# Gated cross-attention and feed-forward layer: silu ahead of rounded h, GpSimd's input work behind the rounding, other orders at the border, end and first batch, biases loaded as rows

**Trace summary.** How to read it: one execution, slowest core, us unless ns; L and a number is a source line. 1 busy time by engine, 2 the same in 40 slices (tenths; PEclk the granted TensorE clock), 3 DMA queues, 4 the chain that set the end, 5 groups by cost and what they waited for, 6 DMA issues and landing times.

```text
span 1286.0 us, 29170 instructions
## 1 busy us (share of the span) xinstructions
PE 1243.1 (97%) x12579; PEld 978.0 (76%) x12579; DVE 779.4 (61%) x1326; ACT 543.0 (42%) x926; POOL 258.1 (20%) x239
## 2 busy tenths in 40 slices
PE   7999999999999999999999999999979999999987
PEld 6898989989898998889899888888644454444443
DVE  5155526536662752665375356535698888888884
ACT  4454454534334343433434343343444444444442
POOL 1011102101110110111111011112144334433431
PEclk9999999999999999999999999999999999999999
DMA  6335423332232323223232323252534443444432
GB/s 182 97 109 162 120 65 108 94 89 65 79 99 56 101 71 88 65 84 106 61 88 67 88 68 94 85 155 76 184 88 103 102 112 91 107 109 101 97 72 66
DMA packets 182458, 123.85 MB, mean 96 GB/s; under 512 B 123258, under 2 KB 148378, under 8 KB 182202
## 3 DMA queue, kind: packets, MB, share of 16 engines
q1 hardware_dynamic: 182330, 121.98, 34.7%
HBM read 79.87 MB, written 19.40 MB: 77 GB/s over the span
## 4 chain that ended last, share of the span: by engine, by line
PE 71%; DVE 21%; ACT 4%; issue 2%; DMA 1%; SPq 0%; ACTq 0%; POOL 0%; DVEq 0%
PE m_banks L1214 16%; PE m_banks L1215 15%; PE m_banks L1216 15%; PE bank L1315 7%; PE m_banks L1358 7%; DVE um L1038 4%; DVE u L1034 4%; PE bank L1291 3%; DVE hround L1025 3%; PE m_banks L1447 2%; PE bank L1331 2%; ACT sg L759 2%; DVE h L1014 2%; DVE bn L1000 1%; DVE hs L1015 1%
## 5 line engine op out<-in xcount | busy, mean ns | idle before, releaser
L1214 PE MATMUL m_banks<-ctxT_hi,wkT_hi 128*128 128x362 f32 x512 | 172.4, 337 | 1.7 <-DVE wkT_lo L893 1.2
L785 ACT ACTIVATE kT_qT<-m_banks,bias_col 128x361 f32<-128x361 f32 x128 | 71.9, 564 | 240.0 <-PE m_banks L1216 238.3
L1126 DVE SCALAR_TENSOR_TENSOR vones<-m_banks,maskT,bv_masked 128x512 f32<-128x512 f32 (+1 forms) x96 | 71.9, 749 | 163.8 <-PE m_banks L1216 163.8
L1215 PE MATMUL m_banks<-ctxT_lo,wkT_hi 128*128 128x362 f32 x512 | 168.7, 329 | 0.0
L1216 PE MATMUL m_banks<-ctxT_hi,wkT_lo 128*128 128x362 f32 x512 | 168.3, 329 | 0.0
L913 DVE TENSOR_TENSOR ctxT_lo<-bank,ctxT_hi 128x512 fp32r<-128x512 f32 (+1 forms) x95 | 62.7, 660 | 173.2 <-ACT ctxT_hi L685 173.0
L1214 PE MATMUL m_banks<-wvT_hi,ctxT_hi 128*128 128x512 f32 (+1 forms) x384 | 157.6, 410 | 0.0
L597 POOL TENSOR_TENSOR bv_masked<-bv_bc,maskT 128x1536 f32<-128x1536 f32 x32 | 89.8, 2808 | 326.0 <-DVE vones L1126 320.9
L1216 PE MATMUL m_banks<-wvT_hi,ctxT_lo 128*128 128x512 f32 (+1 forms) x384 | 151.2, 394 | 0.0
L1215 PE MATMUL m_banks<-wvT_lo,ctxT_hi 128*128 128x512 f32 (+1 forms) x384 | 151.2, 394 | 0.0
L1474 PE MATMUL m_banks<-wgvT,hT 128*128 128x512 bf16 x560 | 130.0, 381 | 21.5 <-DVE u L1034 21.5
(11 more groups left out here) (144 smaller groups left out, 2252.0 us busy)
## 6 DMA issues: line engine op xcount, KB each, us to landing
w_stage<-in_L_ffn_w_gv SPq DMA_DIRECT2D x32, 512.0 KB, 4.1
ctx_nat<-in_ctx SPq DMA_DIRECT2D x31, 512.0 KB, 5.0
w_stage<-in_L_ffn_w_out SPq DMA_DIRECT2D x16, 512.0 KB, 4.3
ctx_nat<-in_ctx SPq DMA_DIRECT2D x32, 210.0 KB, 5.3
attn_scratch<-attn_sb SPq DMA_DIRECT2D x32, 200.0 KB, 3.9
attn_in<-attn_scratch SPq DMA_DIRECT2D x25, 256.0 KB, 3.2
x_in<-in_x SPq DMA_DIRECT2D x25, 256.0 KB, 3.8
out_dram<-o_sb SPq DMA_DIRECT2D x25, 256.0 KB, 2.3
```

The lines of the kernel that those rows point to most:

```text
L785: nc.scalar.activation(kT[:, c, :], m_bank(("kt", r, c))[:, 0:SK], ACT.Identity, bias=bias_col[:, 1, c:c + 1]).then_inc(kt_ok, 1)
L1126: nc.vector.scalar_tensor_tensor(vones[0:n, j, HD:HD + NH * HD], m_bank(("v", r, j))[0:n, :], maskT[0:n, j, b:b + 1], bv_masked[0:n, j, :] ...
L1214: nc.tensor.matmul(out_, lh, rh, start=(k == 0), stop=False)
L1215: nc.tensor.matmul(out_, lh, rl, start=False, stop=False)
```

**Timings so far.**

| | us |
|---|---|
| time, median of 3 runs | 1289.47 (1288.4 to 1290.92) |
| profiled execution, its own time | 1287.79 |
| profiled execution, span | 1286.0 |
| PE (TensorE matmul) busy in the span | 1243.1 (97%) |
| DVE (VectorE) busy | 779.4 (61%) |
| ACT (ScalarE) busy | 543.0 (42%) |
| POOL (GpSimd) busy | 258.1 (20%) |

**Computes.**

```python
def reference(x, ctx_2048, mask_BxS2_ff1, g_xattn, g_ffn, ...):
    # x 32x100x512, ctx 32x361x512, all fp32; H=512, NH=16, HD=32, FD=64
    def _L0_xattn_ref(query, key, value, attention_mask, Wq, bq, Wk, bk, Wv, bv, Wqf, Wkf, Wo, bo):
        q = heads(query, Wq, bq, Sq)          # x @ W.T + b, split in heads
        k = heads(key, Wk, bk, Sk)
        v = heads(value, Wv, bv, Sk)
        q_prime = relu(einsum('bhnd,fd->bhnf', q, Wqf))
        k_prime = relu(einsum('bhnd,fd->bhnf', k, Wkf)) * attention_mask[:, None, :, None]
        kv = einsum('bhnf,bhne->bhfe', k_prime, v)
        qkv = einsum('bhmf,bhfe->bhme', q_prime, kv)
        qk_sum = einsum('bhmf,bhf->bhm', q_prime, sum(k_prime, axis=2))[..., None]
        out = qkv / (qk_sum + 1e-08)
        return out.transpose(0, 2, 1, 3).reshape(B, Sq, H) @ Wo.T + bo
    def _L0_ffn_ref(x, w_norm, w_gv, w_out):
        # act_quant: 8-bit rounding by the row's maximum; weight_quant: ternary
        h = x * rsqrt(mean(x * x, axis=-1, keepdims=True) + EPS) * w_norm
        value, gate = split(act_quant(h) @ weight_quant(w_gv).T, 2, axis=-1)   # 2048 each
        u = value * silu(gate)
        return x + act_quant(u) @ weight_quant(w_out).T
    x = x + tanh(g_xattn[0]) * _L0_xattn_ref(_layernorm(x), ctx_2048, ctx_2048, mask, ...)
    return x + tanh(g_ffn[0]) * _L0_ffn_ref(_layernorm(x), ...)
```

**Change tried.** ScalarE takes the first silu of tile i-1 (from turn 4 on its second too: one on each side of `h_bf16`) ahead of the rest of the turn, and VectorE takes the first product of tile i-1 before the output row of tile i-3. GpSimd starts `lo_part` and `x_part` of tile t+1 only when VectorE has finished rounding h of tile t. In the last turns the norm of tile 24 comes ahead of the gates of tile 22, and the gates of tiles 22, 23 and 24 follow each other. In the first batch the two biases, the two feature maps and the mask are loaded from ScalarE's queue, the biases as 8 rows that TensorE transposes, the maps once, and GpSimd copies them four times; q's weights are turned later and the next context tiles in another order. The diff is cut, and its indentation shortened.

```diff
--- before.py
+++ after.py
...
 mask_nat = recip[0:B, 0:SK]
-fmap_nat = attn_sb[0:FD].rearrange("p a c t -> p (a c t)")[:, 0:2 * P].rearrange("p (i d) -> p i d", i=2)
+fmap_nat = attn_sb[0:FD].rearrange("p a c t -> p (a c t)")[:, 0:2 * HD].rearrange("p (i d) -> p i d", i=2)
+fmap_4 = attn_sb[0:FD].rearrange("p a c t -> p (a c t)")[:, 3 * P:5 * P].rearrange("p (i d) -> p i d", i=2)
+bias_nat = attn_sb[0:2 * KC].rearrange("p a c t -> p (a c t)")[:, 2 * HD:2 * HD + P]
...
-        sp.dma_start(bias_col[:, 1, :], a["L0_xattn_bk"].rearrange("(c p) -> p c", p=P),
-                     allow_slow_non_contiguous=True).then_inc(small_ld, 16)
-        for i, n in enumerate(("L0_xattn_Wqf", "L0_xattn_Wkf")):
-            sp.dma_start(fmap_nat[:, i, :].rearrange("f (h d) -> f h d", h=HPC),
-                         a[n].rearrange("f (o d) -> f o d", o=1).to_broadcast((FD, HPC, HD))).then_inc(small_ld, 16)
-        sp.dma_start(mask_nat, a["mask_BxS2_ff1"]).then_inc(small_ld, 16)
         load_weight("v", wv_ld)
-        sp.dma_start(bias_col[:, 0, :], a["L0_xattn_bq"].rearrange("(c p) -> p c", p=P),
-                     allow_slow_non_contiguous=True).then_inc(small_ld, 16)
         load_weight("q", wq_ld)
...
+        sp.dma_start(gates[:, 0:1], a["g_xattn"].partition_broadcast(P)).then_inc(gates_ld, 16)
+        sp.dma_start(gates[:, 1:2], a["g_ffn"].partition_broadcast(P)).then_inc(gates_ld, 16)
...
-        for i in range(2, NTILE):
+        for i in range(2, NTILE - 1):
...
-            if 3 <= i < NTILE - 1:
+            if i >= 3:
                 store_tile(i - 3)
+        turn_h(NTILE - 1)
+        turn_u(NTILE - 3)
         turn_u(NTILE - 2)
         store_tile(NTILE - 4)
-        store_tile(NTILE - 3)
         turn_u(NTILE - 1)
-        store_tile(NTILE - 2)
-        store_tile(NTILE - 1)
+        for t in range(NTILE - 3, NTILE):
+            store_tile(t)
         sp.wait_ge(out_st, 16 * NTILE)
...
+        pool.wait_ge(small_ld, 16 * SMALL_LOADS)
+        pool.tensor_copy(fmap_4.rearrange("f i (h d) -> f i h d", h=HPC),
+                         fmap_nat.rearrange("f i (o d) -> f i o d", o=1).to_broadcast((FD, 2, HPC, HD))).then_inc(fmap_ok, 1)
...
             powers(t)
             if t + 1 < NTILE:
+                pool.wait_ge(ln, (t + 1) * LN_STEPS)
                 lo_part(t + 1)
                 x_part(t + 1)
...
-        for i in range(2, NTILE + 2):
-            if active(i, 2):
-                t = i - 2
-                pool.wait_ge(us_ok, t + 1)
-                if t:
-                    pool.wait_ge(uq_ok, 2 * t)
-                for w in range(2):
-                    half = slice(w * HID // 2, (w + 1) * HID // 2)
-                    pool.tensor_scalar(uround[:, half], u[:, half], us[:, 3:4], ROUND, ALU.mult, ALU.add
-                                       ).then_inc(uround_ok, 1)
-            if active(i, 0):
-                front(i)
+        def round_u(t):
+
+            pool.wait_ge(us_ok, t + 1)
+            if t:
+                pool.wait_ge(uq_ok, 2 * t)
+            for w in range(2):
+                half = slice(w * HID // 2, (w + 1) * HID // 2)
+                pool.tensor_scalar(uround[:, half], u[:, half], us[:, 3:4], ROUND, ALU.mult, ALU.add
+                                   ).then_inc(uround_ok, 1)
+
+        for i in range(2, NTILE - 1):
+            round_u(i - 2)
+            front(i)
+        front(NTILE - 1)
+        for t in range(NTILE - 3, NTILE):
+            round_u(t)
...
             act.wait_ge(line_ok, t + 1)
+            if t == NTILE - 1:
+                act.wait_ge(o_ok, t - UN + 1)
...
                     if opening and c == 0:
                         for m in range(2, KC):
                             setup_weight("k", m, m)
-                        act.wait_ge(small_ld, 16 * SMALL_LOADS)
-                    if opening and c == 2:
                         setup_small()
+                        act.wait_ge(setup_lo, KC + 1)
                     act.wait_ge(kt_mm, b * KC + c + 1)
                     nc.scalar.activation(kT[:, c, :], m_bank(("kt", r, c))[:, 0:SK], ACT.Identity,
...
+        for i, n in enumerate(("L0_xattn_bq", "L0_xattn_bk")):
+            act.dma_start(bias_nat[i * KC:(i + 1) * KC], a[n].rearrange("(c p) -> c p", p=P)).then_inc(small_ld, 16)
+        for i, n in enumerate(("L0_xattn_Wqf", "L0_xattn_Wkf")):
+            act.dma_start(fmap_nat[:, i, :], a[n]).then_inc(small_ld, 16)
+        act.dma_start(mask_nat, a["mask_BxS2_ff1"]).then_inc(small_ld, 16)
         setup_weight("k", 0, 0)
...
-        for i in range(3, NTILE):
-            if active(i, -1):
-                take_in(i + 1)
+        for i in range(3, NTILE - 2):
+            take_in(i + 1)
             u_bf16(i - 2, 0)
             u_bf16(i - 2, 1)
+            silu(i - 1, 0)
+            if i == 3:
+                silu(i - 1, 1)
             h_bf16(i)
-            silu(i - 1, 0)
+            if i > 3:
+                silu(i - 1, 1)
             base_row(i)
-            for j in range(1, JB):
-                silu(i - 1, j)
-        for j in range(JB):
-            silu(NTILE - 1, j)
+            silu(i - 1, 2)
+            silu(i - 1, 3)
+        take_in(NTILE - 1)
+        u_bf16(NTILE - 4, 0)
+        u_bf16(NTILE - 4, 1)
+        h_bf16(NTILE - 2)
+        base_row(NTILE - 2)
+        silu(NTILE - 3, 0)
+        silu(NTILE - 3, 1)
+        h_bf16(NTILE - 1)
+        base_row(NTILE - 1)
+        silu(NTILE - 3, 2)
+        silu(NTILE - 3, 3)
         for t in range(NTILE - 2, NTILE):
-            u_bf16(t, 0)
-            u_bf16(t, 1)
+            for j in range(JB):
+                silu(t, j)
+            u_bf16(t - 1, 0)
+            u_bf16(t - 1, 1)
+        u_bf16(NTILE - 1, 0)
+        u_bf16(NTILE - 1, 1)
...
+            nc.vector.tensor_copy(bias_col[:], setup_bank(KC)[:, FD:FD + 2 * KC].rearrange("p (i c) -> p i c", i=2))
             nc.vector.tensor_copy(fmap_q[:, FD // 2:FD], setup_bank(KC)[:, FD // 2:FD]).then_inc(setup_lo, 1)
...
         u_scale(0)
         residual_norm(2)
+        products(1, 0)
         weighted(2)
-        products(1, 0)
         scales(2)
+        products(1, 1)
         rounded(2)
-        products(1, 1)
         reciprocals(B - 1)
         products(1, 2)
...
-        for i in range(3, NTILE):
+        for i in range(3, NTILE - 1):
             residual_norm(i)
+            if i == 3:
+                products(i - 1, 0)
+                products(i - 1, 1)
             weighted(i)
             scales(i)
             rounded(i)
-            if i < NTILE - 1:
-                out_row(i - 3)
+            if i > 3 and i < NTILE - 2:
+                products(i - 1, 0)
+            out_row(i - 3)
+            if i < NTILE - 2:
+                for j in range(1 if i > 3 else 2, JB):
+                    products(i - 1, j)
+                u_scale(i - 1)
+        residual_norm(NTILE - 1)
+        products(NTILE - 3, 0)
+        weighted(NTILE - 1)
+        scales(NTILE - 1)
+        products(NTILE - 3, 1)
+        rounded(NTILE - 1)
+        products(NTILE - 3, 2)
+        products(NTILE - 3, 3)
+        u_scale(NTILE - 3)
+        for t in range(NTILE - 2, NTILE):
             for j in range(JB):
-                products(i - 1, j)
-            u_scale(i - 1)
-        for j in range(JB):
-            products(NTILE - 1, j)
-        u_scale(NTILE - 1)
+                products(t, j)
+            u_scale(t)
         for t in range(NTILE - 4, NTILE):
...
+            pe.wait_ge(fmap_ok, 1)
             for i in range(2):
                 n = KC + i
                 pe.wait_ge(setup_lo, n - 1)
-                nc.tensor.transpose(setup_bank(n)[:, 0:FD], fmap_nat[:, i, :], ident[0:FD, 0:FD]
-                                    ).then_inc(setup_t, 1)
+                if i == 0:
+                    nc.tensor.transpose(setup_bank(n)[:, FD:FD + 2 * KC], bias_nat, ident[0:2 * KC, 0:2 * KC])
+                nc.tensor.transpose(setup_bank(n)[:, 0:FD], fmap_4[:, i, :], ident[0:FD, 0:FD]).then_inc(setup_t, 1)
...
                         pe.wait_ge(setup_lo, START_DONE + m + 3)
                         transpose_x(g, mode, m)
-                    pe.wait_ge(wq_ld, 16)
-                    for m in range(2):
-                        setup_weight("q", m, WV_DONE + m)
                     mapped_keys(g, r, (2,))
                     for m in range(2, KC):
                         transpose_x(g, mode, m)
                 turns = not (mode == "last" and r == GB - 1)
-                if turns:
+                if opening:
+                    pe.wait_ge(wq_ld, 16)
+                elif turns:
                     transpose_ctx(g, mode, r + 1, 0)
-                    if not opening:
-                        transpose_ctx(g, mode, r + 1, 1)
+                    transpose_ctx(g, mode, r + 1, 1)
                 else:
...
                     values(g, r, j)
-                    if opening and j < 2:
-                        for m in range(2, 4 if j else 2):
```

(65 more changed lines are left out.)

**Predicted.** VectorE sets the steady pace; with nearly 3 us a tile off its chain, TensorE becomes the limit. Gains of 16 us (steady loop), 4 (end) and 1 (first batch and border) sum to 21 us: 1268 us, range 1261 to 1279.

**After the run.** Run time went down by 0.66%.

The changed kernel takes 1281.27 us (median of 4 executions, 1279.21 to 1282.43); the kernel before takes 1289.52 us (4 executions). The ratio is 0.9934 with a 95% interval of 0.9916 to 0.9951: faster by 0.7%. The forecast was 1268 us, with a range of 1261 to 1279.

The account below looks back on a forecast made before the run.

Parts of the forecast that it names:

- The steady loop: Feed-forward loop: nearly 3 us a tile off VectorE, but only TensorE's 0.81 us of waiting returns; 16 us for about 20 tiles.
- The reason for the long rounding: Rounding h takes 1.58 us beside GpSimd's input work for the next tile; behind the rounding, 0.5 expected, gaining 1.08 us a tile.
- The failed step: At the end, last tiles' gates wait for the norm; the last norm ahead of three tiles of gates gains 4 us.
- The border and the first batch: First batch and the border to the second phase: may give 1 us together.
- this danger: GpSimd's input work late for the next projection: TensorE waits 0.5 us more a tile, giving 1300 us; slower had chance 0.04.
- The last 1.7 us: After the last gate: nothing in the chain of transposes and down products was to get shorter.

**Why the prediction was wrong.**

**The steady loop was right.** The reasoning was that VectorE sets the pace, that the change takes nearly 3 us a tile off its chain, and that TensorE then becomes the limit, so that only its 0.81 us of waiting a tile, 16 us in all, can be given back. Measured are 17.6 us over 18 tiles: 14.11 us a tile before, 13.14 after, with no wait of TensorE left. So 0.98 us a tile came back and not 0.81. What the reasoning didn't say is that either part is enough. GpSimd's wait alone and the order of silu alone each bring the loop to the same 13.14 us, with TensorE waiting for nothing from 1025 to 1195 us: from there on it sets the pace, and the second part brings nothing more.

**The reason for the long rounding was right.** Rounding h takes 1.57 us while GpSimd works on the next tile's input, and 0.49 us after the change. The Trainium skill, page "SBUF — State Buffer", section "SBUF: two separate sides", says that VectorE and GpSimd share a pair of ports, and that of a GpSimd instruction and a VectorE instruction that needs the pair the one that starts first holds it for its whole length while the other is blocked. The trace agrees: with GpSimd's instructions of 1.26 us beside it the rounding takes 1574 ns (in the kernel with silu's order alone), without them 487. The products, which read one operand from PSUM, take 749 ns with that work beside them and 746 without.

**The failed step is the end.** The prediction held that TensorE stands idle at the end because the gates of the last tiles wait for the norm, and that the last norm ahead of three tiles of gates gives 4 us. What TensorE waited for there were VectorE's products, which stood behind that norm: 6.0 us in three waits before, and still 5.7 in three waits after. So the gain didn't come, and a wait for GpSimd and a slower clock came on top. From the down product of tile 20 to that of tile 21 the kernel went from 33.5 to 41.8 us, 8.2 us longer. That loss, 12 us from the forecast, is the main cause of the miss, and the new order is what makes it: with the end's old order put back and all else kept, the stretch took 30.9 us and the kernel 1269.94 us, near the forecast of 1268.

Two things go wrong in the new order. First, the projection of tile 24 comes right behind the down product of tile 20, with the gates of tile 22 no longer in between. Its input comes from GpSimd, which now waits for the rounding of tile 23. In the steady loop the gates of a tile, 6.9 us of matmuls, stand in between, and the input is ready only 2.7 us ahead of the projection (GpSimd's last step on it ends at 1064.73):

```profile
1063.45 1.28 POOL L613 TENSOR_TENSOR aT_lo<-attn_in,aT_hi 128x512 fp32r<-128x512 f32 x1 [1.74 <-DVE hround L1051]
...
1067.45 0.59 PE L1255 MATMUL bank<-woT_hi,aT_hi 128*128 128x512 f32 x1
```

Without those gates the slack is gone. In the changed kernel's chain of waits (start, duration, what):

```profile
1216.04 0.67 DVE x L1025
...
1220.53 0.50 DVE hround L1051
1221.02 0.07 issue
1221.09 1.28 POOL aT_lo L613
1222.37 0.04 issue
1222.41 0.79 PE bank L1255
1223.21 0.43 PE bank L1256
```

TensorE stands still for 3.9 us and comes back at half its clock: its 12 matmuls are 0.43 us apart instead of 0.23, which is another 2.4 us: 6.3 us together. With this input work freed from the wait, the projection waited 2.1 us, ran at the full clock, and the stretch took 37.5 us.

Second, VectorE, which the whole order was to feed, is held up itself. The norm of tile 24 stands ahead of the products of tile 22 in its order and has to wait for that same projection, and the products of tiles 23 and 24 need the one buffer of u that GpSimd is still rounding, with no norm left to do meanwhile. The waits of VectorE in the changed kernel from 1210 to 1264 us (line, waited for: total us, times, longest):

```profile
DVE x L1025 <- PE bank L1257: 6.3, 1, 6.3
DVE u L1060 <- ACT sg L764: 5.3, 5, 2.0
DVE u L1060 <- POOL uround L657: 4.6, 2, 2.3
```

With the input work freed, the 6.3 us fell to 0.9, but the 4.6 us stayed (2.3 in the kernel before), and TensorE still waited 6.0 us in three waits for the products. In both kernels the matmuls behind the second of these waits ran in part at half the clock, 16 of them in 5.31 us and not 3.63. These 1.7 us and the 2.1 us that the projection still waited are nearly all of the 4 us by which the end stayed longer than before. The prediction read a gain off TensorE's idle time before the change, and didn't follow GpSimd's and VectorE's own orders through the new end.

**The border and the first batch were put at a gain of 1 us, and none is shown.** From the weights' sum to the down product of tile 2 the changed kernel took 1.9 us longer than the one before, and 5.3 us longer than the one in which GpSimd's input work for tiles 3, 4 and 24 was freed from the wait: in the changed kernel the projections of tiles 3 and 4 wait 1.9 and 3.6 us for GpSimd. How much of this is the border's own is uncertain, since with the end's old order put back alone the same two waits stood there and the stretch was 2.0 us shorter, because fewer matmuls behind them ran at half the clock. The prediction did name this danger, input work late for the next projection, but for every tile. In the steady loop the 2.7 us of slack keep it away. The first batch alone took 1291.66 us, a ratio of 1.0013 (0.9997 to 1.0029): no gain. There TensorE waits 2.8 us for the low part of the keys' weight, against 1.2 before, and not for the biases, the maps or the mask.

The last 1.7 us go the other way: the last down product took 5.31 us before and 3.63 after, though the prediction saw nothing to gain there. With the order of silu and of the first product alone the stretch from the down product of tile 21 to the end fell by 1.6 us too, and with GpSimd's wait alone it stayed (22.6 us), so it belongs to that order.

**What to carry to other kernels.**

When two changes both relieve an engine that is only 1 us a tile slower than the next one, look at each alone: here the order of silu without the rest took 1265.65 us, 15.6 us less than all parts together, measured each beside the same kernel before. A wait that is free in a pipeline's steady loop must be checked again in its first and last turns, above all where a new order takes away the work that hid it: with the kernel's old orders GpSimd's wait cost nothing there, with the new ones 4.3 us at the end. Follow each engine's order there, and ask for every instruction what stands before it. Idle time of an engine at the end is no gain until the engine that feeds it has been followed too.

**What the runs showed of the hardware.**

The half clock can come back after short waits. The busy time of the changed kernel around the projection of tile 24 (us, length, PE busy, clock, DMA share, GB/s), where TensorE had stood still for 3.9 us, shows the lower of the two levels, 1.2 of 2.4 GHz:

```profile
1222.40:1227.90 5.50, 5.49 (x13) 0.50 0.27 75
1244.90:1248.10 3.20, 3.18 (x9) 0.57 0.00 0
```

The second line follows a wait of 2.3 us, and the 16 matmuls there took 5.31 us. The length of the wait alone doesn't tell. With the input of tile 24 freed, a wait of 2.1 us ahead of the same projection left the clock at 1.00:

```profile
1217.00:1220.00 3.00, 2.94 (x13) 1.00 0.55 105
```

In the kernel before, 16 matmuls behind a wait of 3.2 us took 3.63 us, the time at full clock, and the last 16, behind one of 2.0 us, 5.31:

```profile
1277.42 5.31 PE L1511 MATMUL bank<-woutT,uT 128*128 128x512 bf16 x16 [2.01 <-DMA uT<-uq]
```

The Trainium skill, page "TensorE: Matmul & The Clock Gate", section "HAM oscillation — how this bites in real kernels", says that a wait between bursts of matmuls can let the clock fall, so that the next burst begins slow. The trace agrees for the wait of 3.9 us, where the price is more than half of the wait itself, 2.4 us on top; what tells the short waits with a fall from those without is not shown here.
